# A two-layer graph network on one core: the second layer's load queue put in another order, and the sums between the layers loaded in four transfers

## What was changed

In layer 1 `refill(i)` issues the window of group i + 1 in its third step, where it stood behind all five steps of the refill and the store of a finished window. The store of a finished window goes to the fifth step, and the factors of a group's last step are loaded in the first step of the next refill, behind its index load. In the middle the sums of all 100 node tiles come in four transfers (2, 4, 7 and 7 chunks), issued one behind another at the start, into `h_all`, which grows from 96 to 97 columns per tile; before, they came chunk by chunk into two buffers, the load of chunk c + 2 waiting for the last use of chunk c. VectorE's loop over the chunks is written out. Some semaphores are merged.

```diff
-        h_all = sb("h_all", [P, NT * C])
+        h_all = sb("h_all", [P, NT * C1])
+        s_all = h_all[0:NP, :].rearrange("p (n c) -> p n c", c=C1)
...
+        S_PARTS = (0, 2, 6, 13, NCH)
+        s_in = [sem(f"s_in{m}") for m in range(len(S_PARTS) - 1)]
...
             def middle_chunk(*at):
-                lagging(next_sums, 0, *at)
                 lagging(lambda *a: store_u(1, *a), 2, *at)
                 lagging(store_h1, 0, *at)
...
-            for b in range(2):
-                load_sums(b, b)
+            for m in range(len(s_in)):
+                tiles = slice(S_PARTS[m] * CH * C1, S_PARTS[m + 1] * CH * C1)
+                sp.dma_start(h_all[0:NP, tiles], sums_v[0][:, tiles]).then_inc(s_in[m], 16)
...
-            def refill(i, end, store):
+            def refill(i, first, end, store, more):
                 for j in range(STEPS):
                     sp.wait_ge(L1.rows_used, ONE + STEPS * (i - 1) + j + 1)
                     load_indices(1, i, j)
-                    if j:
+                    if not (first and j == 0):
                         sp.wait_ge(P_out, ONE + STEPS * (i - 1) + j)
-                        load_factors(i, j - 1)
+                        if j:
+                            load_factors(i, j - 1)
+                        else:
+                            load_factors(i - 1, STEPS - 1)
                     if j == 1 and end:
                         load_end(i - 2)
-                sp.wait_ge(P_out, ONE + STEPS * i)
-                load_factors(i, STEPS - 1)
-                if store:
-                    store_end(i - 3)
+                    if j == 2 and more:
+                        load_window(i + 1)
+                    if j == 4 and store:
+                        store_end(i - 3)
...
             with sp.Fori(3, G - 1) as i:
-                refill(i, True, True)
-                load_window(i + 1)
-            refill(G - 1, True, True)
+                refill(i, False, True, True, True)
+            refill(G - 1, False, True, True, False)
+            sp.wait_ge(P_out, ONE + STEPS * (G - 1))
+            load_factors(G - 1, STEPS - 1)
...
             def message_sums(c, i, b):
-                dve.wait_ge(s_in[b], 16 * (i + 1))
+                if c in S_PARTS:
+                    dve.wait_ge(s_in[S_PARTS.index(c)], 16)
...
-            over_chunks(dve, middle_chunk)
+            for c in range(NCH):
+                middle_chunk(c, c // 2, c % 2)
```

More of the change, by code:

```diff
@@ L199, in build_gnn @@
         bias_rows = sem("bias_rows")
-        identb_ready = sem("identb_ready")
-        repeat_ready, we_spread = sem("repeat_ready"), sem("we_spread")
+        we_spread = sem("we_spread")
         first_out, param_in, dst_in, xall_in = (sem(n) for n in ("first_out", "param_in", "dst_in", "xall_in"))
@@ L260, in build_gnn @@
         msg_squared, msg_added = sem("msg_squared"), sem("msg_added")
-        s_in = [sem(f"s_in{b}") for b in range(2)]
+        S_PARTS = (0, 2, 6, 13, NCH)
+        s_in = [sem(f"s_in{m}") for m in range(len(S_PARTS) - 1)]
         y_scaled, y_added, y_ready = (sem(n) for n in ("y_scaled", "y_added", "y_ready"))
@@ L515, in general_part @@
                 in_general(sp, k, (lambda: general_zero(k), lambda t: general_loads(k, t)) + (general_end,) * k)
[L517 to L524, removed]
             def store_h1(c, i, b):
@@ L578, in refill @@
                     load_indices(1, i, j)
-                    if j:
+                    if not (first and j == 0):
                         sp.wait_ge(P_out, ONE + STEPS * (i - 1) + j)
-                        load_factors(i, j - 1)
+                        if j:
+                            load_factors(i, j - 1)
+                        else:
+                            load_factors(i - 1, STEPS - 1)
                     if j == 1 and end:
                         load_end(i - 2)
-                sp.wait_ge(P_out, ONE + STEPS * i)
-                load_factors(i, STEPS - 1)
-                if store:
-                    store_end(i - 3)
[L590 to L593, removed]
+                    if j == 2 and more:
+                        load_window(i + 1)
+                    if j == 4 and store:
+                        store_end(i - 3)
+            refill(1, True, False, False, True)
+            refill(2, False, True, False, True)
             with sp.Fori(3, G - 1) as i:
-                refill(i, True, True)
-                load_window(i + 1)
-            refill(G - 1, True, True)
+                refill(i, False, True, True, True)
+            refill(G - 1, False, True, True, False)
+            sp.wait_ge(P_out, ONE + STEPS * (G - 1))
+            load_factors(G - 1, STEPS - 1)
             load_end(G - 2)
@@ L744, in _ @@
             pe.wait_ge(param_in, 16 * N_PARAMS)
-            pe.wait_ge(repeat_ready, 1)
+            pe.wait_ge(bias_rows, 2)
             nc.tensor.matmul(ps[0:RB, 5, 0:C], repeat, we_in[:, :], start=True, stop=True).then_inc(we_spread, 1)
@@ L788, in _ @@
             pe.wait_ge(we_ready, 1)
-            pe.wait_ge(identb_ready, 1)
+            pe.wait_ge(base_cast, 2)
             attributes_T(0)
@@ L1131, in _ @@
                     act.wait_ge(const_ready, N_CONSTS)
-                    nc.scalar.copy(ident_b[:, :], ident[:, :]).then_inc(identb_ready, 1)
+                    nc.scalar.copy(ident_b[:, :], ident[:, :]).then_inc(base_cast, 1)
             def coefficient_root(n):
@@ L1403, in _ @@
             nc.vector.tensor_copy(repeat.rearrange("p (t k) -> p t k", k=KE),
-                                  ident[0:KE, 0:KE].unsqueeze(1).to_broadcast([KE, RB // KE, KE])).then_inc(repeat_ready, 1)
+                                  ident[0:KE, 0:KE].unsqueeze(1).to_broadcast([KE, RB // KE, KE])).then_inc(bias_rows, 1)
             dve.wait_ge(dst_in, 32)
@@ L1813, in message_sums @@
             def message_sums(c, i, b):
-                dve.wait_ge(s_in[b], 16 * (i + 1))
+                if c in S_PARTS:
+                    dve.wait_ge(s_in[S_PARTS.index(c)], 16)
                 y3 = y_ch[b][:, :].rearrange("p (a b) -> p a b", b=C)
-                step(nc.vector.tensor_tensor(y3, s_ch[b][:, :, 0:C], rows[:, 0, :].unsqueeze(1).to_broadcast([NP, CH, C]), ALU.mult),
+                step(nc.vector.tensor_tensor(y3, s_all[:, c * CH:(c + 1) * CH, 0:C], rows[:, 0, :].unsqueeze(1).to_broadcast([NP, CH, C]), ALU.mult),
                      y_scaled, c + 1)
@@ L1820, in message_sums @@
                 for j in range(CH):
-                    last = nc.vector.scalar_tensor_tensor(y3[:, j, :], rows[:, 1, :], s_ch[b][:, j, C:C1], y3[:, j, :],
+                    last = nc.vector.scalar_tensor_tensor(y3[:, j, :], rows[:, 1, :], s_all[:, c * CH + j, C:C1], y3[:, j, :],
                                                           ALU.mult, ALU.add)
```

## The computation

```python
nf  = mlp(x, W_node, ...);  ef = mlp(edge_attr_4, W_edge, ...)
agg = seg(mlp(concat(x[src], x[dst], ef), W_msg, ...), dst)
x   = layernorm(x + agg + nf)                                  # layer 0
e   = relu(concat(x[src], x[dst]) @ Wm1 + bm1) @ Wm2 + bm2
m   = seg(e * edge_attr_96, dst)
x   = layernorm(x + relu(concat(x, m) @ Wu1 + bu1) @ Wu2 + bu2)  # layer 1
```

## The kernel as it stood

| | |
|---|---|
| median of 3 runs (lowest, highest) | 8354.23 us (8353.39, 8357.56) |
| the profiled execution: time, span | 8357.62 us, 8355.9 us |
| busy: PE, POOL, DVE, ACT | 81%, 71%, 45%, 41% |
| granted TensorE clock, 1500 to 4300 us (mostly layer 0) | 0.89 |
| granted TensorE clock, 6000 to 8000 us (layer 1) | 0.85 |
| first sums loaded in the middle | 3954.95 us |
| first gather of layer 1 starts | 4086.42 us |
| last gather of layer 1 starts, takes | 8327.96 us, 0.94 us |

### Profiler output for the unedited kernel

The page is one execution under the profiler, slowest core; times in us unless marked ns, Lnnn a source line. Parts: engine busy times, 40 slices in busy tenths (PEclk is TensorE's granted clock), DMA queues, the critical chain, the costliest instruction groups (busy, mean ns, idle before and its releaser), DMA issues.

```text
span 8355.9 us, 200244 instructions
## 1 busy us (share of the span) xinstructions
PE 6806.4 (81%) x67998; PEld 6534.1 (78%) x67998; DVE 3767.8 (45%) x9009; ACT 3410.6 (41%) x6092; POOL 5918.6 (71%) x6267
## 2 busy tenths in 40 slices
PE   7777799999999877777677777777777777777777
PEld 7666689999999877777677777777777777777777
DVE  2799977667777544444422222222222222222222
ACT  3577766666666544444322222222222222222222
POOL 7777777777777777776376666666666666666666
PEclk9999999999999887887688888888888888888888
DMA  5433345555555444444333333223323332233332
GB/s 149 128 102 102 94 137 152 151 151 152 151 151 152 136 123 124 123 124 111 103 80 77 77 77 77 76 76 77 77 76 77 77 77 76 76 76 77 77 77 69
DMA packets 804246, 866.85 MB, mean 104 GB/s; under 512 B 425580, under 2 KB 701708, under 8 KB 804208
## 3 DMA queue, kind: packets, MB, share of 16 engines
q0 software_dynamic: 200000, 307.60, 15.3%
q1 hardware_dynamic: 433646, 361.06, 15.0%
q10 hardware_dynamic: 170562, 197.71, 8.4%
HBM read 673.25 MB, written 192.45 MB: 104 GB/s over the span
## 4 chain that ended last, share of the span: by engine, by line
PE 38%; POOL 30%; issue 14%; DMA 9%; SPq 8%; DVE 1%; POOLq 0%; ACT 0%; DVEq 0%; ACTq 0%
POOL grows L667 29%; PE ps L978 11%; PE ps L986 8%; PE ps L976 7%; PE ps L823 7%; SPq L543 6%; DMA h_all<-h_rows 3%; DMA grows<-source_rows,idx 3%; PE ps L815 2%; DMA idx<-in_src 2%; DVE hm L1645 1%; POOL x_all L650 1%; DMA s_ch<-sums 1%; PE ps L958 1%; SPq L562 1%
## 5 line engine op out<-in xcount | busy, mean ns | idle before, releaser
L667 POOL DMA_INDIRECT grows<-source_rows,idx x6175 | 5845.1, 947 | 2381.0 <-issue 1806.1
L823 PE MATMUL ps<-hm,onehot 128*128 128x97 f32 (+1 forms) x12500 | 1701.7, 285 | 241.7 <-ACT hm L1219 241.3
L1178 ACT COPY onehotT<-ps 128x640 bf16<-128x640 bf16 x1252 | 857.4, 685 | 2320.8 <-PE ps L815 2305.1
L823 PEld LDWEIGHTS ps<-hm,onehot 128*128 128x128 f32 x12500 | 1567.5, 200 | 260.3 <-ACT hm L1219 258.0
L1645 DVE TENSOR_TENSOR hm<-ps,pre 128x480 f32<-128x480 f32 x625 | 411.2, 658 | 2859.3 <-PE ps L986 2859.3
L978 PE MATMUL ps<-ident,grows 128*96 128x128 f32 x6250 | 1442.3, 317 | 0.0
L976 PE MATMUL ps<-onehotT,win 128*96 128x128 bf16 x9375 | 1156.6, 238 | 6.8 <-DMA grows<-source_rows,idx 6.0
L1571 DVE TENSOR_TENSOR onehot<-ps,rel 128x640 f32<-128x640 f32 x1254 | 1030.6, 822 | 198.6 <-PE ps L823 149.1
L1148 ACT ACTIVATE heT<-ps,cols 96x640 f32<-96x640 f32 x1251 | 962.1, 789 | 188.9 <-DVE ea L1518 165.2
L976 PEld LDWEIGHTS ps<-onehotT,win 128*96 128x96 bf16 x9375 | 1002.2, 139 | 12.6 <-issue 6.5
L978 PEld LDWEIGHTS ps<-ident,grows 128*96 128x96 f32 x6250 | 895.3, 187 | 0.0
(11 more groups left out here) (188 smaller groups left out, 7081.5 us busy)
## 6 DMA issues: line engine op xcount, KB each, us to landing
pre<-gathered_queue ACTq DMA_DIRECT2D x625, 240.0 KB
pre<-in_edge_attr SPq DMA_DIRECT2D x625, 240.0 KB, 2.5
gathered_queue<-grows SPq DMA_DIRECT2D x610, 240.0 KB
grows<-source_rows,idx POOLq DMA_INDIRECT x6175
idx<-in_src SPq DMA_DIRECT2D x1235, 2.5 KB
eas<-in_edge_attr ACTq DMA_DIRECT2D x251, 50.0 KB
h_all<-h_rows SPq DMA_DIRECT2D x250, 48.0 KB, 1.8
source_rows<-u_st SPq DMA_DIRECT2D x40, 234.4 KB
```

The source lines that it names most:

```text
L667: pool.indirect_dma_start(out=grows[:, j, t * C:(t + 1) * C], out_offset=None, in_=srows[k], in_offset=bass.IndirectOffsetOnAxis(ap=idx[:, ...
L823: last = nc.tensor.matmul(ps[:, 6, 0:WIDTH[k]], onehot[:, j, t * P:(t + 1) * P], hm[:, j, t, 0:WIDTH[k]], start=False, stop=(j == STEPS - ...
L1178: nc.scalar.copy(onehotT[:, j, :], flat_b[:, 2 * bank * BANK:2 * bank * BANK + ST * P]).then_inc(s.T_copied, 1)
```

## A guess before measuring

Once TensorE's 7.5 us window wait goes, POOL's gathers were to bound layer 1 at 31.2 us a group. Savings of 330 (layer 1), 5 (end) and 12 (middle), some 347 us, gave 8007 us, between 7985 and 8070.

## On the chip

The kernel now needs 4.1% less time.

The changed kernel takes 8014.95 us (median of 4 runs, 8010.81 to 8025.03) against 8355.9 us for the kernel before in the same session (8353.39 to 8359.32). The ratio is 0.9593, 95% interval 0.9577 to 0.961. The profiled execution is the slowest of the four, with 8025.03 us; its span is 8023.2 us, against 8355.9.

A forecast was written before the change was run, and what follows sets the result against it.

The forecast's parts named there:

- two engines hold each other back: Layer 1, every group: TensorE stands 7.5 us before the window's transpose; POOL waits for late first indices queued behind the window.
- Of 7.5 us a group only 2.7 come back: Layer 1: a group's 25 gathers on POOL take over the path at 31.2 us a group; saving 323 to 339 us.
- the 26.5 us that the prediction left to TensorE: Layer 1: what remains of a 34 us group once TensorE's whole wait for the window goes.
- The end: After layer 1's last gather: TensorE, some steps behind before, follows it closely and gives back an estimated 5 us more.
- The slower way in the prediction: Layer 1: short gather waits hold TensorE's clock low, a group 40 us, the time about 9100 us; held unlikely.
- The middle: the step that failed: Middle: with all sums under way at the start, about 16 chunks save 0.8 us each, some 12 us.
- this danger, that the stores become the limit: Middle: the exception attached to the some 12 us saving from starting all sums' loads early; no size given.
- the 347 forecast: Whole kernel: the summed saving, 330 + 5 + 12, some 347 us less.

## Afterwards

### Why the prediction was right on the whole, and wrong in the middle

**Main cause.** The kernel became 341 us faster because the window of a coming group is now loaded some 16 us ahead of its use: in one group (start, us, what) the load goes out at 5998.88 and the transpose starts at 6015.30.

```profile
5998.88 0.33 SPq L540 DMA_DIRECT2D h_all<-h_rows  x1
...
6015.30 0.31 PE L952 MATMUL ps<-ident,h_all 128*96 128x128 f32 x1
```

Before, the SP queue sent it only when the group's last factors and a finished window's store were out, and TensorE stood 7.5 us in every group until it landed. The SP queue and the transpose of the kernel before, around one group's start (start, us, what, wait ahead of it):

```profile
6002.33 0.33 SPq L551 DMA_DIRECT2D pre<-in_edge_attr  x1
...
6005.30 0.35 SPq L562 DMA_DIRECT2D out_nodes<-h_all  x1
...
6008.06 0.33 SPq L548 DMA_DIRECT2D h_all<-h_rows  x1
...
6010.17 0.45 PE L958 MATMUL ps<-ident,h_all 128*96 128x128 f32 x1 [7.68 <-DMA h_all<-h_rows]
```

The last factors go out at 6002.33, the store 3.0 us later, the window 2.8 us after that. Most of both gaps is the read of a base from memory (`base_of`, L543), which the queue does once for the store and once for the window. In the chain of waits of the same group (start, us, what):

```profile
6002.71 1.30 SPq L543
...
6004.21 0.64 SPq L543
...
6005.69 1.09 SPq L543
...
6006.98 0.64 SPq L543
...
6008.06 1.99 DMA h_all<-h_rows
```

So of the 7.68 us some 4.6 go by in these two reads (6002.71 to 6005.11 and 6005.69 to 6007.88) and 2.0 in the window's landing; the transfers ahead of it cost little. Whether reading the bases early, with the window left in its place, would have done as well was not tried. With the window's load and its read moved and nothing else changed, the kernel took 8007.61 us against 8353.55. The place of the window's load is therefore the cause, and the other moves in the queue add nothing that can be seen. The whole change is not faster than this one edit: the fastest of its four runs took 8010.81 us, and its middle, as told below, is 6 us longer.

**The late first indices were a consequence.** The prediction had two engines hold each other back: TensorE waiting for the window, and POOL for the next group's first indices, which come late because no slot is released meanwhile and because they queue behind the window. Only TensorE's wait is a cause, and the place of the indices in the queue counts for nothing. With those indices loaded ahead and the window left late, the kernel took 8362.25 us, and POOL's waits for indices were 379.8 us in 4000 us, as long as the 379.1 us of the kernel before. With the window early and the indices left behind the last factors and the store, these waits were 1.5 us in 3700.

**Of 7.5 us a group only 2.7 come back, since POOL takes over.** This step held. The prediction gave 3903 to 3919 us from the first to the last gather of layer 1; it was 3909.2, or 31.27 us a group where it had been 33.9. With two of five gathers left out of each step, the changed kernel ran at 24.3 us a group, on TensorE's own pace; the 26.5 us that the prediction left to TensorE were step times at a granted clock of 0.85, and these 24.3 are at 1.00. So 31.27 - 24.3, some 7 us a group, is what POOL's gathers withhold from TensorE now.

**The end.** TensorE was expected to follow the last gather more closely, for 5 us. The stretch from the last gather to the end fell from 27.0 to 19.4 us, by 7.6.

**The clock.** The slower way in the prediction was that short waits in every step hold TensorE at its lower clock. Short waits did come, 392 of 1.3 us in 3700 us, but the granted clock in layer 1 rose from 0.85 to 0.94 (the stretch 4200 to 7900 us, the last three figures being clock, DMA share and GB/s):

```profile
4200.00:7900.00 3700.00, 3175.12 (x31099) 3090.63 (x31097) 1101.32 (x2487) 986.01 (x2010) 2798.18 (x2958) 0.94 0.33 84
```

The reason that the prediction gave for holding this way unlikely, layer 0 with such waits at a clock of 0.89, was weaker than it looks. The 0.89 is of a stretch that takes in the middle, at 0.50; from 1500 to 3900 us the clock was 0.91, and TensorE's short waits there were for ScalarE and not for gathers.

**The middle: the step that failed.** The prediction took the 11.5 us of two chunks, against 4.9 for each of the first, as time that an earlier start of the loads would save, and counted 12 us of gain. The middle became 6.0 us longer, from 131.5 to 137.5 us. Its transfers were short of DMA engines, not late. The old middle, 3960 to 4080 us:

```profile
3960.00:4080.00 120.00, 69.54 (x300) 60.37 (x300) 89.03 (x406) 60.81 (x160) 0.00 (x0) 0.50 0.31 114
```

The DMA share was 0.31, which is what five engines of sixteen make when they are busy throughout; in the changed kernel it was 0.30 to 0.31. A chunk brings in 0.24 MB of sums and stores twice as much, 0.72 MB together, and at 5.76 us a chunk that is 125 GB/s. In the changed kernel, with the loads under way, it was 130. So the old pace was about what these engines carried, and an earlier start takes no byte off them; that nothing else held the old pace was not tried. The Trainium skill, "DMA: Bandwidth & Descriptors", section "Why a DMA increments its semaphore by 16 and not by 1", says that a transfer is split over the largest number of engines, up to 16, that divides the slowest dimension of both sides. By that rule the 125 partitions of these transfers give five engines, an estimated share of 5/16 = 0.31, and the trace agrees.

The four transfers that now bring in the sums carry 4.85 MB (100 tiles of 97 numbers of 4 bytes, on 125 partitions), which at the 130 GB/s measured there is 37 us. Issued all at once, they fill these engines, and the first stores of finished rows, issued behind them on the same queue, wait: one took 28.2 us, and ScalarE stood 19.7 us for the buffer. The prediction had named this danger, that the stores become the limit, but gave it no price. After that each chunk took 4.92 us, as predicted, but this gave back less than the stall took.

With each of the four loads cut into one of 120 partitions and one of 5, the DMA share rose to 0.88 in the first 13 us, the store took 17.67 us and the middle 124.5 us, 7.0 less than before the change. So the number of engines is a cause of the stall. What holds the remaining 9.2 us of ScalarE's wait was not tried apart.

**The total, and what is luck in it.** The miss of 18 us in the middle was too small, beside 341 us, to carry the total out of the range. That 341 lies only 6 us from the 347 forecast is in part luck: the parts that the profiled execution shows add up to 332.7, and the other three runs were 10 to 14 us faster than it, in parts that no profile shows.

### What to carry to other kernels

Where an engine waits for a transfer in every round of a loop, look first at what stands ahead of that transfer in its queue: here the landing took 2 us of the 7.7, and most of the rest was two reads of a base from memory. Before counting the whole wait as gain, work out the pace of the engine that runs next to it; here the gathers, 25 of 1.25 us, let only a third of it come back. Before loading more at once, look at the DMA share of the stage together with its rate. In the old middle the share stood at 0.31 and the rate at 125 GB/s, close to the 130 GB/s that these engines carried in the changed kernel, and more transfers in flight delayed the stores behind them. The share alone does not tell: with the loads done, the changed kernel showed 0.30 at 101 GB/s while its chunks kept their 4.92 us.

### What the runs showed of the hardware that was not expected

TensorE's granted clock in layer 1 went with its waits: 0.85 with a wait of 7.5 us in each group, 0.94 with waits of 1.3 us in the mean, 1.00 with no wait at all, when two of five gathers were left out. TensorE of the changed kernel after one of the short waits (start, us, what, wait ahead of it):

```profile
6004.53 0.34 PE L970 MATMUL ps<-onehotT,win 128*96 128x128 bf16 x3 [1.88 <-DMA grows<-source_rows,idx]
...
6005.86 0.53 PE L970 MATMUL ps<-onehotT,win 128*96 128x128 bf16 x3
...
6007.46 2.04 PE L980 MATMUL ps<-wm,heT 97*128 97x96 f32 x10
...
6010.96 0.33 PE L970 MATMUL ps<-onehotT,win 128*96 128x128 bf16 x3
...
6013.04 1.25 PE L980 MATMUL ps<-wm,heT 97*128 97x96 f32 x10
```

The three products of L970 take 0.34 us right behind the wait of 1.88 us, then 0.53, and 0.33 again in the next step; the ten of L980 took 2.04 us here and 1.25 in the next step. The fall to the lower of the two levels (1.2 and 2.4 GHz) thus showed some time after the wait and not right behind it. Through the slow stretch POOL's gathers kept their 1.25 us.
